# First expert layer as 20 block products for each group of weights instead of 22

## The edit

The first layer of a group becomes a bilinear scheme over 2 column tiles, 4 slices of 128 inputs and 3 token blocks, with 20 block products (`multiply`) into four PSUM banks. Its 20 token forms are made once, before group 0, on VectorE (27 sums in all, one more form on ScalarE) and split in ten pairs (`form_lows` and its counterpart on ScalarE). The weight forms are 18 tiles of 128 columns for each group, from 15 operations on GpSimd; `w_high` and `w_rest` split them. ScalarE copies six partial results of a group out of PSUM, and VectorE makes eleven mixing sums. All three token blocks are now computed 418 wide (the last is padded). TensorE, ScalarE and VectorE take their work in a new order, the last gelu and the last three splits of an even group are done in the odd group after it, and the weight loads have new conditions. The removed lines of the TensorE, ScalarE and VectorE programs, which the kernel above shows, are left out here.

```diff
-TBLOCKS = [(0, 416), (416, 832), (832, 1250)]
-TBW = 416
+TBLOCKS = [(0, 418), (418, 836), (836, 1250)]
+TBW = 418
...
+    B1, B2, BC, BX = 4, 5, 6, 7
+    PRODUCTS = counts("D B1 C1 A1 A2 E B2 A3 B3 A4 F B4 A5 B5 C2 A6")
+    COPIES = counts("P6 F9 P18 F2 F6 A4")
+    MIXES = counts("T12 T00 O00 T02 O02 T01 T11 V O12 O01 O11")
+    ACTIVE_AT = {(2, 0): 1, (0, 0): 2, (2, 1): 3, (0, 1): 4, (1, 0): 5, (1, 1): 6}
+    CUT_AT = {(2, 0): 1, (0, 0): 2, (0, 1): 3, (1, 0): 4, (2, 1): 5, (1, 1): 6}
...
-                    sp.wait_ge(w1_lo, n)
-                    sp.wait_ge(s_sum, 4 * n)
+                    sp.wait_ge(w_lo, 3 * (n - 1) + 2)
+                    sp.wait_ge(w_sum, w_summed(n - 1, "U13"))
...
             def weight_sums(n):
...
-                q.tensor_tensor(s2, s1, a11, ALU.subtract).then_inc(s_sum, 1)
-                q.wait_ge(s_sum, 4 * n + 3)
-                q.tensor_tensor(s4, a12, s2, ALU.subtract).then_inc(s_sum, 1)
+                    q.wait_ge(product, made(n - 2, "A6"))
+                total(U3, raw(1, 0), ALU.subtract, raw(1, 1))
+                total(U1, raw(0, 1), ALU.subtract, raw(0, 2))
+                total(U2, raw(0, 2), ALU.subtract, raw(1, 2))
+                q.wait_ge(w_sum, w_summed(n, "U3"))
+                total(U4, raw(0, 1), ALU.add, u[:, U3, :])
+                total(U5, u[:, U3, :], ALU.subtract, raw(1, 3))
...
+                total(U13, u[:, U12, :], ALU.subtract, raw(1, 0))
             weight_sums(0)
-            q.wait_ge(moved, 7)
...
+            def w_high(n):
+                to = g.whi[n % 2]
...
+                a.activation(to[:, H0K0:H1K0 + 1, :].rearrange("p u c -> p (u c)"), raw1[:, 0, :],
+                             ACT.Copy).then_inc(w_hi, 1)
+                a.activation(to[:, H0K2:H0K3 + 1, :], raw1[:, 2:4, 0:128], ACT.Copy).then_inc(w_hi, 1)
+                a.wait_ge(w_sum, w_summed(n, "U13"))
+                a.activation(to[:, U1:U15 + 1, :], g.wsum[n % 2][:, U1:U15 + 1, :], ACT.Copy).then_inc(w_hi, 1)
...
             for G in range(GROUPS):
...
+                copy(G, "P6", "D", 0, 1, BX)
+                copy_v(G)
+                copy(G, "P18", "C1", 1, 1, BC)
                 if G == 0:
                     branches()
+                if G % 2 == 0:
+                    w_high(G + 1)
+                else:
+                    high(G - 1, 1, 0)
+                    high(G - 1, 2, 1)
+                    gelu(G - 1, "O11", 1, 1)
+                copy(G, "F2", "A2", 0, 0, B1)
+                if G % 2:
+                    high(G - 1, 1, 1)
+                else:
+                    w2_high(G)
+                copy(G, "F6", "B2", 2, 0, B2)
+                if G % 2:
+                    w2_high(G)
+                gelu(G, "O00", 2, 0)
+                copy(G, "A4", "A4", 1, 0, B1, scale=-1.0)
+                high(G, 2, 0)
+                gelu(G, "O02", 0, 0)
+                high(G, 0, 0)
...
+            def multiply(G, bank, form, start=False):
+                at, w = FORM_AT[form], WEIGHT_OF[form]
+                if G == 0:
+                    t.wait_ge(x_lo, at // 2 + 1)
+                return cut_products(t, g.psum[:, bank, 0:TBW], (g.whi[G % 2][:, w, :], g.wlo[G % 2][:, w, :]),
+                                    (form_high(at, at + 1)[:, 0, :], g.xlo[:, at, :]), start, True, again=not start)
...
+            def first_layer(G):
                 Q = G // 2
+                t.wait_ge(w_lo, 3 * (G + 1))
+                if G:
+                    t.wait_ge(mixed, summed(G - 1, "O02"))
+                multiply(G, BX, 6, True).then_inc(product, 1)
+                if G:
+                    t.wait_ge(mixed, summed(G - 1, "V"))
+                multiply(G, B2, 11, True).then_inc(product, 1)
+                if G:
+                    t.wait_ge(mixed, summed(G - 1, "O01"))
+                multiply(G, BC, 18, True).then_inc(product, 1)
+                if G:
+                    t.wait_ge(active, activated(G - 1, 2, 1))
+                multiply(G, B1, 15, True).then_inc(product, 1)
+                if G == 1:
+                    t.wait_ge(branched, 2)
+                    t.wait_ge(biased, 3)
                 if G % 2:
+                    second(Q, 0, (0,))
+                    second(Q, 1, (0,))
+                    second(Q, 0, (1,))
+                    second(Q, 1, (1,))
                 elif Q:
+                    second(Q - 1, LATE, range(4))
+                t.wait_ge(mixed, summed(G, "T12"))
+                multiply(G, B1, 5).then_inc(product, 1)
+                if G % 2 == 0 and Q:
+                    second(Q - 1, LATE + 1, range(4))
+                t.wait_ge(copied, copies(G, "P6"))
+                multiply(G, BX, 10, True).then_inc(product, 1)
+                t.wait_ge(copied, copies(G, "F9"))
+                multiply(G, B2, 9).then_inc(product, 1)
+                t.wait_ge(copied, copies(G, "F2"))
+                multiply(G, B1, 13)
+                multiply(G, B1, 16).then_inc(product, 1)
+                t.wait_ge(copied, copies(G, "F6"))
+                multiply(G, B2, 0)
+                multiply(G, B2, 4).then_inc(product, 1)
+                t.wait_ge(mixed, summed(G, "T00"))
+                multiply(G, B1, 7).then_inc(product, 1)
+                t.wait_ge(mixed, summed(G, "O00"))
+                multiply(G, BX, 14, True).then_inc(product, 1)
+                t.wait_ge(mixed, summed(G, "T02"))
+                multiply(G, B2, 17).then_inc(product, 1)
+                t.wait_ge(copied, copies(G, "A4"))
+                multiply(G, B1, 1)
+                multiply(G, B1, 19).then_inc(product, 1)
+                t.wait_ge(mixed, summed(G, "T01"))
+                multiply(G, B2, 2)
+                multiply(G, B2, 8).then_inc(product, 1)
+                t.wait_ge(copied, copies(G, "P18"))
+                multiply(G, BC, 3).then_inc(product, 1)
+                t.wait_ge(mixed, summed(G, "T11"))
+                multiply(G, B1, 12).then_inc(product, 1)
...
+                v.tensor_tensor(to[:, U1:U15 + 1, :], g.wsum[n % 2][:, U1:U15 + 1, :],
+                                of[:, U1:U15 + 1, :].bitcast(F32), ALU.subtract).then_inc(w_lo, 1)
...
+            def mix_t12(G):
+                to = slot_of(hid, G, 0, 1)
+                v.wait_ge(product, made(G, "A1"))
+                v.wait_ge(copied, copies(G, "P6"))
+                v.tensor_tensor(to, bank(B1, 0), to, ALU.add).then_inc(mixed, 1)
+            def mix_t00(G):
+                to = slot_of(hid, G, 2, 0)
+                v.wait_ge(product, made(G, "A3"))
+                v.wait_ge(copied, copies(G, "F6"))
+                v.tensor_tensor(to, bank(B1, 2), to, ALU.add).then_inc(mixed, 1)
+            def mix_o00(G):
+                to = slot_of(hid, G, 2, 0)
+                v.wait_ge(mixed, summed(G, "T00"))
+                v.tensor_tensor(to, bank(BX, 2), to, ALU.add).then_inc(mixed, 1)
...
+            def form_lows(p, last_reader=None):
+                v.wait_ge(x_hi, p + 1)
+                if last_reader:
+                    v.wait_ge(x_sum, SUMS[last_reader])
+                v.tensor_tensor(g.xlo[:, 2 * p:2 * p + 2, :], g.xsum[:, 2 * p:2 * p + 2, :],
+                                form_high(2 * p, 2 * p + 2).bitcast(F32), ALU.subtract).then_inc(x_lo, 1)
             s = g.steps.on(v)
             norm = NormSteps(v, s, g, stats)
...
+            v.wait_ge(x_sum, SUMS["G"])
+            total(form_sum(15), x_block(3, 0), ALU.subtract, part("G"))
+            total(form_sum(10), x_block(0, 0), ALU.subtract, form_sum(11))
             node_logits(2)
+            total(form_sum(3), x_block(0, 1), ALU.add, form_sum(11))
+            total(form_sum(14), x_block(0, 2), ALU.subtract, form_sum(11))
+            form_lows(0, "F14")
+            v.wait_ge(x_sum, SUMS["F10"])
+            total(form_sum(9), x_block(3, 0), ALU.add, form_sum(10))
+            total(form_sum(13), x_block(2, 0), ALU.add, form_sum(16))
+            form_lows(1)
+            form_lows(2, "F9")
+            v.wait_ge(x_sum, SUMS["F3"])
+            total(form_sum(17), part("A"), ALU.subtract, form_sum(3))
+            total(form_sum(4), x_block(3, 2), ALU.subtract, form_sum(9))
+            total(form_sum(19), form_sum(1), ALU.subtract, part("F"))
+            total(form_sum(2), x_block(3, 1), ALU.add, form_sum(3))
+            total(form_sum(12), form_sum(7), ALU.subtract, x_block(3, 0))
+            form_lows(3, "F4")
+            form_lows(4, "F13")
+            form_lows(5, "F12")
+            mix_t12(0)
+            form_lows(6)
+            form_lows(7, "F19")
+            form_lows(8)
+            form_lows(9, "F2")
             for G in range(GROUPS):
...
+                Q = G // 2
+                if G:
+                    mix_t12(G)
                 if G % 2:
                     add_b2(Q)
+                    low(G - 1, 1, 0)
+                    low(G - 1, 2, 1)
+                    low(G - 1, 1, 1)
+                else:
```

(185 more changed lines are left out.)

360 lines of the change are left out of this document (135 added, 225 removed).

## The computation

```python
    b, s, dim = x.shape                              # 1250 tokens, dim 512
    flat_x = x.reshape(b * s, dim)
    leaf_probs = _leaf_probs(flat_x, rw, rb)         # a soft tree of depth 3
    h = jnp.einsum('nd,edh->neh', flat_x, w1) + b1[None]      # 8 experts, 512 -> 2048
    h = jax.nn.gelu(h, approximate=False)
    y = jnp.einsum('neh,ehd->ned', h, w2) + b2[None]          # 2048 -> 512
    out = jnp.einsum('ned,ne->nd', y, leaf_probs)
```

## Where the time went without the edit

| | value |
|---|---|
| time, median of 3 (lowest to highest) | 2363.72 us (2363.37 to 2366.75) |
| profiled execution: time; span | 2362.39 us; 2360.6 us |
| busy over the span: PE, DVE, ACT, POOL | 2232.0, 1358.8, 919.0, 408.6 us |
| stretch of 1000 to 1500 us, busy: PE, DVE, ACT, POOL | 500.00, 279.42, 193.26, 85.90 us |
| the same stretch: granted clock (share of full speed) | 1.00 |
| chain that ended last: share of PE | 73% |
| mean of a POOL sum of weights, 128x256 (lines 1741, 1742, 1744, 1746; 700 to 2300 us) | 743, 1725, 1085, 1048 ns |

### One profiled run, no edit

One profiled execution on the slowest core, in us unless ns is written; L12 is line 12 of the kernel. 1 busy time (PEld: TensorE's weight loads), 2 busy tenths in 40 slices (PEclk: granted clock), 3 DMA queues, 4 the chain that ended last, 5 costly groups with the idle time before them and its releaser, 6 DMA issues.

```text
span 2360.6 us, 31808 instructions
## 1 busy us (share of the span) xinstructions
PE 2232.0 (95%) x12255; PEld 1978.7 (84%) x12255; DVE 1358.8 (58%) x2143; ACT 919.0 (39%) x1474; POOL 408.6 (17%) x378
## 2 busy tenths in 40 slices
PE   3998998579999999999999999999999999999999
PEld 3887996449678888888888888888888888888887
DVE  7995356645465555555555555555555555555554
ACT  1335335245354344343334444443333443433332
POOL 1553000110121121121111121121111121121110
PEclk9999998689999999999999999999999999999999
DMA  2000202250011111111111111111111111111111
GB/s 69 2 2 1 72 1 81 83 162 14 27 41 36 45 43 43 45 44 42 36 37 42 44 45 42 43 45 36 36 41 45 36 50 45 36 45 41 36 36 53
DMA packets 70689, 101.92 MB, mean 43 GB/s; under 512 B 5519, under 2 KB 40927, under 8 KB 70543
## 3 DMA queue, kind: packets, MB, share of 16 engines
q1 hardware_dynamic: 67243, 94.20, 12.2%
q0 software_dynamic: 3040, 5.19, 0.8%
q10 hardware_dynamic: 260, 0.51, 0.1%
HBM read 92.14 MB, written 7.74 MB: 42 GB/s over the span
## 4 chain that ended last, share of the span: by engine, by line
PE 73%; DVE 1%; ACT 1%; issue 0%; DVEq 0%
PE psum L528 24%; PE psum L529 24%; PE psum L530 24%; DVE x_sums_lo L2144 0%; PE psum L1902 0%; ACT f_rows L522 0%; DVE stats L486 0%; DVE x_rows L2154 0%; PE psum L1892 0%; DVE norm_shift L495 0%; ACT x_sums_hi L1806 0%; PE psum L1909 0%; ACT L1836 0%; ACT dev L517 0%; DVE x_sums L2167 0%
## 5 line engine op out<-in xcount | busy, mean ns | idle before, releaser
L529 PE MATMUL psum<-w_lo,hidden_hi 128*125 128x512 f32 x1280 | 506.2, 395 | 0.0
L528 PE MATMUL psum<-w_hi,hidden_hi 128*125 128x512 f32 x1280 | 505.1, 395 | 0.0
L530 PE MATMUL psum<-w_hi,hidden_lo 128*125 128x512 f32 x1280 | 504.7, 394 | 0.0
L2132 DVE SCALAR_TENSOR_TENSOR x_rows<-psum,leaf_by_token,x_rows 125x512 f32<-125x512 f32 x320 | 232.5, 747 | 301.2 <-PE psum L530 301.2
L2105 DVE TENSOR_TENSOR hidden_lo<-hidden,hidden_hi 128x416 fp32r<-128x416 f32 (+1 forms) x384 | 258.9, 674 | 198.3 <-ACT hidden_hi L1852 198.2
L1741 POOL TENSOR_TENSOR w_sums<-w_raw 128x256 f32<-128x256 f32 x64 | 48.8, 762 | 1407.9 <-PE psum L530 1329.5
L530 PEld LDWEIGHTS psum<-w_hi,hidden_lo 128*125 128x125 f32 x1280 | 237.4, 185 | 60.7
L528 PEld LDWEIGHTS psum<-w_hi,hidden_hi 128*125 128x125 f32 x1280 | 237.9, 186 | 53.7
L529 PEld LDWEIGHTS psum<-w_lo,hidden_hi 128*125 128x125 f32 x1280 | 237.0, 185 | 53.0
L1841 ACT ACTIVATE hidden<-hidden,b1cols 128x416 f32<-128x416 f32 x192 | 122.8, 640 | 310.8 <-DVE hidden L2089 253.6
L1830 ACT ACTIVATE first_product<-psum 128x416 f32<-128x416 f32 x64 | 33.3, 520 | 516.5 <-PE psum L530 516.5
(11 more groups left out here) (335 smaller groups left out, 3955.2 us busy)
## 6 DMA issues: line engine op xcount, KB each, us to landing
w_raw<-in_w SPq DMA_DIRECT2D x128, 512.0 KB, 3.4
expert_raw<-in_experts SPq DMA_DIRECT2D x8, 1024.0 KB, 5.7
expert_results_d<-expert_results SPq DMA_DIRECT2D x16, 160.0 KB, 4.6
x_rows<-in_x SPq DMA_DIRECT2D x1, 2500.0 KB
c_rows_d<-c_rows SPq DMA_DIRECT2D x10, 250.0 KB
W_raw<-in_gnn_W SPq DMA_DIRECT2D x4, 512.0 KB, 4.2
W_raw<-in_gnn_W SPq DMA_DIRECT2D x1, 2048.0 KB, 9.9
b_by_token<-in_b SPq DMA_DIRECT2D x8, 256.0 KB, 3.8
```

Of the source, the lines that this page charges most:

```text
L528: t.matmul(out, stat[0], mov[0], start=start, stop=False, skip_group_check=again)
L529: t.matmul(out, stat[0], mov[1], start=False, stop=False, skip_group_check=again)
L530: return t.matmul(out, stat[1], mov[0], start=False, stop=stop, skip_group_check=again)
L2132: v.scalar_tensor_tensor(out=g.x_rows[:, i, :], in0=g.psum[0:TR, i % Y_BANKS, :], scalar=g.leaf[:, i, e:e + 1], in1=g.x_rows[:, i, :], op0 ...
```

## Expected

The prediction took TensorE's gapless passes to set the time in the expert layers. From 2363.7 us it took 70 for fewer passes and added 20 for stalls and 10 for the first group: 2324 us, between 2300 and 2355.

## On the chip

Change in run time: -2.3%.

The change makes the kernel faster: 2311.47 us (2309.54 to 2313.04) against 2365.23 us (2363.37 to 2367.09) in the same rounds, a ratio of 0.977 (95% interval 0.9755 to 0.9789).

What follows compares the result with a forecast made beforehand.

Steps and rivals of the forecast that it cites:

- Six passes of 0.19 us a group, about 70 us over 63 groups: First expert layer on TensorE: 60 passes a group for 66, 1.1 us less a group, all on the path.
- 0.6 us of stall a pair of groups, 20 us: Expert layers: TensorE waits for VectorE's mixing sums, slowed beside GpSimd's weight sums; 20 us added in all.
- half a microsecond of slack in VectorE's chain of mixing sums: First expert layer: products now wait for VectorE's mixing sums, with about half a microsecond to spare.
- The first group, 10 us lost: Group 0: VectorE's token sums and remainders precede most mixing until about 679 us; group 0 ends near 684 us.
- The forecast's list, 27 sums and ten splits: VectorE before most mixing of group 0: 27 token sums of 0.5 us and ten remainders of 1.0 us.
- The way to a slower kernel, late weight sums on GpSimd, 2384 us: GpSimd's fifteen late sums hold VectorE's queue; TensorE stalls 2.5 us a pair, 80 us; slower had chance 0.12.

## Review

### Why the prediction was right

The forecast was 2324 us, within 2300 to 2355, and faster; the kernel took 2311.5 us, against 2365.2 us before the change. The main cause of the outcome: TensorE, which streams without a gap through the expert layers, has six passes fewer in each of 64 groups. The same removal in the old scheme alone, with two products of 22 left out, gave 73.1 us, and two products more a group in the new scheme cost 71.0 us. The medians differ by 53.8 us, the two profiled spans by 51.6 us; the latter are read here.

- **Six passes of 0.19 us a group, about 70 us over 63 groups.** Right in kind, a little large as a net gain. From group 1 to the end 63.2 us were gained. Six passes at before's mean step of 0.1896 us are 71.7 us; the 60 left start 0.1910 us apart when undisturbed, which takes back 5.3 us (63 x 60 x 0.0014), and longer steps, by 0.05 to 0.1 us each, take 3.3 us (0.0009 a pass). Part of the wider step is the width of 418 for 416 columns (0.1900 us for 0.1893); 0.0010 us a pass above that is unexplained.
- **0.6 us of stall a pair of groups, 20 us.** This term was mis-sized: about 3 us were lost, in waits so small that the list of waits shows none. The term was 17 us too high; against it, the gain by the passes was put some 4 us too high and the loss of the first group 2 us too low. That is 11 of the 12.5 us by which the sum missed; the rest lies between the medians and the profiled executions. The reasoning behind the term, half a microsecond of slack in VectorE's chain of mixing sums, put the slack too high: with two operations more, of 1.52 us together, in each pair of groups, the kernel took 2350.8 us, 39 us more instead of 49, so the slack is 0.3 to 0.4 us a pair in the mean, and none in four pairs of ten. With so little slack the 20 us could still be missed by so much because VectorE's row, without the two, comes late by 0.1 us a pair in the mean only. The rise of VectorE's work from 279 to 361 of 500 us just fits.
- **The first group, 10 us lost.** Right in cause and nearly in size: group 1 starts 11.65 us later, at 685.03 us, where the forecast had group 0 end at 684 us. Counted from the last turned tile, which came 0.9 us earlier in that execution, it is 12.55 us. The row of VectorE that the forecast names sets it: its mixing sum for the tenth product started at 679.09 us, the forecast said about 679. The forecast's list, 27 sums and ten splits, is 23.5 us long and does not fill the 27 us it gave from 652 us on; in the trace the splits ended near 675.2 us, and 3.9 us of weight remainders followed before that sum. With the token sums cut to 64 columns the kernel ran 6.7 us faster. The granted clock fell to 0.80 between 650 and 700 us for 0.97 before, which was not foreseen; it cost next to nothing, since after its nine last slow passes TensorE came to a product whose mixing sum ended only at 679.7 us.
- **The way to a slower kernel, late weight sums on GpSimd, 2384 us.** It did not happen. The sums of 128 columns took 0.46 us alone and up to 0.9 us beside VectorE, and even with each made twice the kernel took 2336.5 us, below the one before. What GpSimd costs first is VectorE's speed: an operation of 414 columns took 0.83 us beside it, for 0.59 alone.

### What to carry to other kernels

Where the bottleneck engine streams without a gap, a scheme with fewer products is worth its passes (73.1 us measured for 72.7 counted), as long as the longer row of sums on the other engines fits; count that row with the durations that its operations have beside the neighbour engine, not alone. A list of waits that shows nothing does not mean slack, and it counts too little where it shows something, since it leaves out what lies under the modelled end of a pass; the steps from start to start show both. A small extra load on the suspected engine measures how much there is. And work that is prepared once stands in full before the first group: put first what the first mixing sums need, and move out of it, on every engine, what only a later group reads, but not behind the last thing that the next stage waits for.

### What the runs showed of the hardware

- At a granted clock of 1.00 TensorE's passes of 384 columns start 0.176 us apart although a weight load takes 0.19 us in the trace; 416 columns 0.1893 us, 418 columns 0.1900 to 0.1910 us, 512 columns 0.232 us. The step goes by the columns, 0.454 to 0.458 ns each, down to 384.
- VectorE and GpSimd slow each other, and in these traces only in operations of one kind: with both operands in SBUF VectorE takes 0.83 us for 414 columns beside GpSimd (0.59 alone), and GpSimd 0.8 to 0.9 us for a sum of 128 columns (0.46 alone); the mixing sum at 1304.39 us, which reads PSUM, took 0.58 us beside a GpSimd sum. The Trainium skill ("SBUF — State Buffer", the section on SBUF's two separate sides) says that the two share a pair of ports as an exclusive lock for a whole instruction, and that on VectorE's side it is taken, among others, by operations with two SBUF inputs, against a GpSimd operation that reads SBUF. The trace agrees in which operations are slowed; that one blocks the other fully, no run here was made to show.
- In group 0 of the kernel after TensorE's passes started 0.35 us apart from 662.50 to 665.42 us and 0.19 us apart behind that. After a wait of 5.05 us, from 671.49 us on, they were at 0.35 us again, and stayed so through another wait of 0.9 us until 679.18 us (granted clock 0.80 over the 50 us).
- Spacing the token forms' rows 424 elements apart instead of 418, which moves other buffers too, with the same work, made the kernel 4.5 us faster. VectorE's bias additions beside GpSimd got shorter (0.89 and 0.90 us in two runs for 0.98 in the mean) and TensorE's steps of 0.24 us and more in the first layer fewer (9 for 32 between 800 and 2200 us). Why is open.
